# A cross-network tower on one core: block products in two 64-row halves, two blocks at a time

## The chip, the cores and the metric

The kernel runs on one core of one Trainium2 chip. The time is the device time of one launch in microseconds (us). One core of its engines is at work: TensorE (PE, with PEld for its weight loads), VectorE (DVE), ScalarE (ACT), GpSimd (POOL) and the DMA queue of SyncE (SP).

## What is computed

```python
e = jnp.stack([tbl_0[ids[:, 0]], ..., tbl_39[ids[:, 39]]], axis=1)   # 1024 samples x 40 fields x 16
x = e
for k in (k0, k1, k2):                                  # 128 outputs each
    x = jnp.einsum('bhd,bmd,ohm->bod', x, e, k)
    outputs.append(jnp.sum(x, axis=-1))
z = jnp.concatenate(outputs, axis=1)                    # 1024 x 384
h = jnp.concatenate([z, dense_ctx], axis=1)             # 1024 x 400
h = jnp.maximum(h @ W_top1 + b_top1, 0.0)
h = jnp.maximum(h @ W_top2 + b_top2, 0.0)
y = h @ W_top3
```

All is in float32. Of the third layer only the sum over the 16 dimensions d is needed. So the kernel never forms that layer: for each sample it takes the product of the second layer's result x2 (128 x 16) with e (16 x 40), and multiplies these products G by k2.

## The kernel before

**Tiling.** A column is one (sample, dimension) pair. 512 columns (32 samples) are a quad, and there are 32 quads. 128 columns (8 samples) are a block, so a quad has 4 blocks and there are 128 blocks. 16 blocks (128 samples) are a tile. The first quad is loaded in two units of 256 columns, so the unit v of quad n is n + 1.

**Layer 1** (`layer1`, L466): the field rows are multiplied with shifted copies of themselves by VectorE (`pair`, L679, four steps a quad, one operand copied to PSUM by ScalarE's `copy_first`), and seven float32 products of 120 rows by 512 columns add up in the PSUM bank `x1_ps`. ScalarE takes the high part of the result (`take_x1`, L585), VectorE the low part (L684) and the sum over d (`take_z1`, L689, which counts `z1_out`).

**Layer 2** (`layer2`, L487 to L489): for each block ten chunks, and for each chunk three products of 128 x 128 by 512 columns in the fp32r type (high x high, high x low, low x high). Half of the chunks (A) go to `y_act` and are scaled on ScalarE (`scale_chunk`, L596) and added up on GpSimd (`add_chunk`, L431); the other half (V) go to `y_dve` and are scaled and added on VectorE (`sum_chunk`, L711). `merge` (L723) adds the partial sums to `x2`. The factors are the scalars `ec`, the field values turned by TensorE (`scalars`, L457, four transposes of 40 rows into `g_ps`) and copied out by ScalarE (`take_scalars`, L579).

**Block product** (`gram`, L498): for each block one float32 product of `x2` (128 rows x 128) with the block-diagonal `ebd` (128 rows x 8 samples x 41), which `place_diagonal` (L344) writes with eight DMAs a quad. The result has 328 columns in `g_ps`. The rows 16 b to 16 b + 15 of `ebd` are nonzero for sample b alone. ScalarE copies it to `G` (`take_gram`, L605). After every 16 blocks, layer 3 (L508) makes 40 products of `k2` with `G` into the same bank, in five parts of eight, and ScalarE takes the sum out (`take_z`, L613).

Each float32 product appears in the trace as two matmuls and two weight loads (x256 for 128 block products); an fp32r product and a transpose appear as one.

**The order** is written out by hand. TensorE, ScalarE and VectorE all run the same loop over blocks b and slots u, ten slots a block, one chunk a slot. Even slots are V chunks, odd slots A chunks. What is not a chunk has a place in this loop: `GRAM_AT` = 2 and `GRAM_LAG` = 2 (the product of block b stands in block b + 2, slot 2, on TensorE, and in slot 4 on ScalarE), `L3_AT`, `Z_AT`, and `FRONT`, whose numbers are slots from the start of the ten-slot blocks of the quad before (a negative one is earlier still). In a slot TensorE runs the chunk, then the block product, then the layer 3 part, then the scalars or layer 1. Two rings bound how far TensorE may run ahead: two `y_act` banks, three `y_dve` banks. All eight PSUM banks are in use: two `y_act`, three `y_dve`, `x1_ps`, `g_ps`, `f_ps`.

The SP queue runs, for each quad n: the load of quad n + 2 (after layer 1 of quad n), `place_diagonal(n + 1)` (after its `ec` and after the block products of quad n - 1), the store of quad n + 3 (after GpSimd's gathers).

Of the kernel before, what the change touches and what calls it, by code (L numbers as in the profile page):

```python
# [64 lines left out]
def slots():  # L65

    out, at = [], 0
    for b in range(BLOCKS):
# [4 lines left out]
        for u in range(size):  # L73
# [5 lines left out]
            else:  # L79
# [12 lines left out]

FRONT = {'first': (-33,), 'pair': (-25, -17, -6, 2), 'layer1': (-6, -2, 5, 6, 11, 16, 20), 'scalars': (6,), 'ec': (10,), 'x1_high': (20,), 'x1_low': (22,), 'z1': (28,)}
FRONT_OF_2 = {"first": (1,), "pair": (3, 6, 9, 11), "layer1": (9, 11, 13, 15, 17, 19, 20), "scalars": (5,),
              "ec": (6,), "x1_high": (21,), "x1_low": (22,), "z1": (24,)}
FRONT_OF_3 = {"first": (-8,), "pair": (-6, -2, 2, 6), "layer1": (1, 3, 6, 9, 13, 17, 19), "scalars": (-4,),
              "ec": (-3,), "x1_high": (20,), "x1_low": (21,), "z1": (24,)}
FRONT_OF_4 = {"first": (-17,), "pair": (-15, -10, -5, 2), "layer1": (-4, 0, 5, 7, 11, 16, 20), "scalars": (6,),
              "ec": (10,), "x1_high": (20,), "x1_low": (22,), "z1": (28,)}
FRONT_OF_5 = {"first": (-26,), "pair": (-23, -16, -6, 2), "layer1": (-6, -2, 5, 6, 11, 16, 20), "scalars": (6,),  # L100
              "ec": (10,), "x1_high": (20,), "x1_low": (22,), "z1": (28,)}

# [21 lines left out]
for _name in FRONT:  # L124
    for _v in range(1, len(UNITS)):
        for _i in range(len(FRONT[_name])):
            STEPS_AT.setdefault(place(_name, _i, _v), []).append((_name, _i, _v))


def front_steps(b, u):  # L130
    return STEPS_AT.get((b, u), ())


def cin_tower(nc, e_rows, e_half, dense_t, ids, base, table, w1, b1, w2, b2, w3, k0_first, k0_second, k1_t, k2_t, out):
# [5 lines left out]
    with ExitStack() as ctx:  # L140
        def sb(name, shape, dt=F32):
            return ctx.enter_context(nc.sbuf_tensor(name, shape, dt))
# [169 lines left out]
        def _(sp):  # L312
# [127 lines left out]
        def _(pe):  # L440
# [8 lines left out]
            def scalars(v):  # L449
                n, at, cols = UNITS[v]  # L450
                pe.wait_ge(first_in[lane(v, 2)], loaded_count(v))
                if v:
                    b, u = place("scalars", 0, v)
                    grams = max(b + (u >= GRAM_AT) - GRAM_LAG, 0)
                    wait_g_ps(v, grams, max(grams - 1, 0) // TB)
                for j in range(at // P, (at + cols) // P):
                    ins = nc.tensor.transpose(g_ps[:, j * M:(j + 1) * M], rotated[n % 2][0:M, FIRST, j * P:(j + 1) * P],  # L457
                                              ident[0:M, 0:M])
# [31 lines left out]

            def gram(b):
                n = b // JB
                pe.wait_ge(x2_ready, b + 1)
                if b % JB == 0:
                    pe.wait_ge(placed[n % 2], placed_count(n))
                units = 1 + sum((b + GRAM_LAG, GRAM_AT) > place("scalars", 0, v) for v in range(1, len(UNITS)))
                wait_g_ps(units, b, b // TB)
                nc.tensor.matmul(g_ps[:, 0:BB * M1], x2[b % 2][:], ebd[n % 2][:, b % JB, :, :].rearrange("p b m -> p (b m)"),  # L498
                                 start=True, stop=True).then_inc(g_done, 1)

            def layer3(t, part):
                if part == 0:
                    pe.wait_ge(g_out, (t + 1) * TB)
# [15 lines left out]
            for b in range(BLOCKS):  # L519
                for u, chunk in enumerate(SLOTS[b]):  # L520
                    if chunk is not None:
                        layer2(*chunk)
                    if u == GRAM_AT and b >= GRAM_LAG:
                        gram(b - GRAM_LAG)
                    if b >= TB and (b % TB, u) in L3_AT:
                        layer3(b // TB - 1, L3_AT[b % TB, u])
                    for name, i, v in front_steps(b, u):
                        if name == "scalars":
                            scalars(v)
                        elif name == "layer1":  # L530
                            layer1(v, i)
            for b in range(BLOCKS - GRAM_LAG, BLOCKS):
                gram(b)
            for part in range(len(L3_AT)):
# [29 lines left out]
        def _(act):  # L564
# [7 lines left out]
            def take_scalars(v):  # L572
                n, at, cols = UNITS[v]
                act.wait_ge(scalars_turned, v + 1)
                if n >= 4:
                    act.wait_ge(acc_step, block_count(JB * (n - 3) - 1))
                    act.wait_ge(placed[n % 2], placed_count(n - 4))
                first, end = at // P, (at + cols) // P
                nc.scalar.copy(ec[n % 4][:, first:end, :], g_ps[:, first * M:end * M].rearrange("p (j m) -> p j m", m=M))\  # L579
                    .then_inc(ec_ready, 1)  # L580
# [18 lines left out]

            def take_gram(b):  # L600
                act.wait_ge(g_done, b + 1)
                k = b % TB
                if k == 0 and b:
                    act.wait_ge(z3_done, b // TB)
                nc.scalar.copy(G[:, :, k * BB:(k + 1) * BB],  # L605
                               g_ps[:, 0:BB * M1].rearrange("p (b m) -> p m b", m=M1)).then_inc(g_out, 1)

            def take_z(t):
                samples = slice(t * P, (t + 1) * P)
                act.wait_ge(g_out, (t + 1) * TB)  # L610
# [18 lines left out]
            for b in range(BLOCKS):  # L629
                for u, chunk in enumerate(SLOTS[b]):  # L630
                    if chunk is not None and chunk[0] == "A":
                        scale_chunk(*chunk[1:])
                    if u == G_AT and b >= GRAM_LAG:
                        take_gram(b - GRAM_LAG)
                    if b >= TB and (b % TB, u) == Z_AT:
                        take_z(b // TB - 1)
                    for name, i, v in front_steps(b, u):
# [4 lines left out]
                        elif name == "x1_high":  # L642
                            take_x1(v)
            for b in range(BLOCKS - GRAM_LAG, BLOCKS):
                take_gram(b)

# [23 lines left out]
        def _(dve):  # L670
# [45 lines left out]
            def merge(b):  # L716
                dve.wait_ge(acc_step, block_count(b))
                if b >= 2:
                    dve.wait_ge(g_done, b - 1)
# [3 lines left out]
                nc.vector.tensor_reduce(x2[b % 2][:], terms.rearrange("p k o -> p o k"), AX.X, ALU.add)\  # L723
                    .then_inc(x2_ready, 1)
# [35 lines left out]

            dve.wait_ge(g_done, BLOCKS)
            lows = list(zip(operands, operands_hi, operands_lo)) + [
# [64 lines left out]
```

## Time and profile before

| | |
|---|---|
| median of 3 runs | 1332.97 us (1332.7 to 1337.54) |
| profiled execution, its own time | 1336.19 us |
| its span, first to last instruction | 1334.4 us |
| granted TensorE clock, mean | 0.993 of full |
| TensorE busy | 1286.0 us, 96% |
| VectorE / ScalarE / GpSimd busy | 1019.3 / 833.1 / 972.7 us |
| matmuls | 5482 |

Busy time of TensorE counts pipelined instructions whose ends are modelled, so the length of a piece of work is better read from the starts of what stands before and behind it.

### The profile page before, as it was taken

Reading aid. Unit: us, or ns where it says so; the run is one execution under the profiler, and the core shown is the slowest. Engines: PE = TensorE matmul, PEld = TensorE weight load, DVE = VectorE, ACT = ScalarE, POOL = GpSimd, SP = SyncE. Lnnn points to the kernel's source line nnn. Section 1 sums busy time; section 2 is a strip of 40 time slices with the busy share of each in tenths; the row PEclk is TensorE's granted clock in tenths of the full one; section 3 lists DMA queues with packets and bytes.
Section 4 is the critical chain, followed back from the end, with each engine's and each line's share of the span. In section 5 each row is a group of like instructions: output and inputs, shape, how many; then the busy total and the mean of one; then the engine's idle time right before and its main releaser. Section 6 shows DMA issues by size and latency. Waiting matters only on the chain.

```text
span 1334.4 us, 20762 instructions
## 1 busy us (share of the span) xinstructions
PE 1286.0 (96%) x5482; PEld 966.8 (72%) x5482; DVE 1019.3 (76%) x2924; ACT 833.1 (62%) x2861; POOL 972.7 (73%) x846
## 2 busy tenths in 40 slices
PE   2999999999999999999999999999999999999988
PEld 1676777777777777777777777777777777777866
DVE  4777885888868886788858888688867888588853
ACT  3566664666656665666646666566756667466832
POOL 7778985888868886688858888688866888555710
PEclk9899999999999999999999999999999999999989
DMA  6623331333312223232213333122222322120000
GB/s 178 152 67 74 89 69 39 68 69 67 67 25 53 66 66 69 65 68 55 51 36 68 69 67 67 31 53 60 66 68 66 68 60 48 34 66 21 26 0 1
DMA packets 130114, 81.17 MB, mean 61 GB/s; under 512 B 91131, under 2 KB 98811, under 8 KB 129868
## 3 DMA queue, kind: packets, MB, share of 16 engines
q1 hardware_dynamic: 119606, 77.08, 23.7%
q0 software_dynamic: 10240, 2.64, 3.1%
q8 instruction: 44, 0.72, 0.2%
q14 instruction: 74, 0.61, 0.2%
q10 hardware_dynamic: 150, 0.12, 0.0%
HBM read 73.23 MB, written 3.94 MB: 58 GB/s over the span
## 4 chain that ended last, share of the span: by engine, by line
PE 92%; DMA 2%; POOL 2%; ACT 1%; DVE 1%; issue 1%; SPq 0%; POOLq 0%; DVEq 0%
PE x_ps L466 14%; PE y_act L487 11%; PE y_act L488 11%; PE y_act L489 11%; PE y_dve L487 10%; PE y_dve L488 10%; PE y_dve L489 10%; PE g_ps L508 6%; PE g_ps L498 5%; POOL partial L431 1%; DMA ebd<-ec 1%; ACT scaled L596 1%; PE g_ps L457 1%; POOL e L391 1%; DMA rotated<-e_half 1%
## 5 line engine op out<-in xcount | busy, mean ns | idle before, releaser
L596 ACT ACTIVATE scaled<-y_act,ec 128x128 f32<-128x128 f32 x2572 | 734.9, 372 | 401.3 <-PE y_act L489 395.1
L711 DVE SCALAR_TENSOR_TENSOR partial<-y_dve,ec,partial 128x128 f32<-128x128 f32 x2528 | 701.7, 342 | 253.4 <-PE y_dve L489 231.2
L431 POOL TENSOR_TENSOR partial<-partial,scaled 128x512 f32<-128x512 f32 x387 | 499.7, 1291 | 102.4 <-ACT scaled L596 78.1
L391 POOL DMA_INDIRECT e<-in_table,ids_all x320 | 306.2, 957 | 56.4 <-issue 23.3
L487 PE MATMUL y_act<-k1h,x1h 128*128 128x512 f32 x643 | 336.4, 523 | 1.8 <-issue 1.7
L487 PE MATMUL y_dve<-k1h,x1h 128*128 128x512 f32 x637 | 279.0, 438 | 2.2 <-DVE partial L711 1.2
L431 POOL TENSOR_TENSOR partial<-scaled 128x512 f32<-128x512 f32 x128 | 164.8, 1287 | 139.6 <-ACT scaled L596 132.0
L488 PE MATMUL y_act<-k1l,x1h 128*128 128x512 f32 x643 | 253.1, 394 | 0.0
L489 PE MATMUL y_act<-k1h,x1l 128*128 128x512 f32 x643 | 252.0, 392 | 0.0
L488 PE MATMUL y_dve<-k1l,x1h 128*128 128x512 f32 x637 | 249.4, 392 | 0.0
L489 PE MATMUL y_dve<-k1h,x1l 128*128 128x512 f32 x637 | 249.0, 391 | 0.0
L466 PE MATMUL x_ps<-rotated,k0s 120*128 120x512 f32 (+1 forms) x462 | 232.0, 587 | 0.9 <-DVE rotated L679 0.9
L487 PEld LDWEIGHTS y_act<-k1h,x1h 128*128 128x128 f32 x643 | 121.0, 188 | 60.5 <-issue 31.8
L488 PEld LDWEIGHTS y_act<-k1l,x1h 128*128 128x128 f32 x643 | 121.5, 189 | 54.2 <-issue 29.1
L487 PEld LDWEIGHTS y_dve<-k1h,x1h 128*128 128x128 f32 x637 | 119.9, 188 | 43.9 <-DVE partial L711 16.4
L488 PEld LDWEIGHTS y_dve<-k1l,x1h 128*128 128x128 f32 x637 | 119.8, 188 | 40.0 <-issue 16.9
L679 DVE TENSOR_TENSOR rotated<-f_ps,rotated 120x1024 f32<-120x1024 f32 (+2 forms) x132 | 138.2, 1050 | 5.4 <-DMA rotated<-e_rows 2.8
L723 DVE TENSOR_REDUCE x<-partial 128x128 f32<-128x512 f32 (+1 forms) x128 | 140.8, 1100 | 0.0
L489 PEld LDWEIGHTS y_act<-k1h,x1l 128*128 128x128 f32 x643 | 120.8, 188 | 26.9
L489 PEld LDWEIGHTS y_dve<-k1h,x1l 128*128 128x128 f32 x637 | 119.7, 188 | 25.6
L498 PE MATMUL g_ps<-ebd,x 128*128 128x328 f32 x256 | 94.0, 449 | 14.9 <-ACT z L613 6.9
L466 PEld LDWEIGHTS x_ps<-rotated,k0s 120*128 120x128 f32 x462 | 88.1, 193 | 19.8 <-issue 1.9
(123 smaller groups left out, 548.3 us busy)
## 6 DMA issues: line engine op xcount, KB each, us to landing
rotated<-e_rows SPq DMA_DIRECT2D x93, 560.0 KB
rotated<-e_rows SPq DMA_DIRECT2D x93, 80.0 KB
e<-in_table,ids_all POOLq DMA_INDIRECT x320, 2.9
ebd<-ec SPq DMA_DIRECT2D x256, 10.0 KB
G<-in_k_t SPq DMA_DIRECT2D x5, 512.0 KB, 8.4
k<-in_k_t SPq DMA_DIRECT2D x1, 2560.0 KB, 17.5
e_rows<-e SPq DMA_DIRECT2D x31, 80.0 KB, 2.4
rotated<-e_half SPq DMA_DIRECT2D x6, 280.0 KB
```

Of the source, the lines that this page charges most:

```text
L391: pool.indirect_dma_start(e[n % 3][:, g * D:(g + 1) * D], None, table, bass.IndirectOffsetOnAxis(ap=ids_all[:, n, g:g + 1], axis=0))\
L431: nc.gpsimd.tensor_tensor(into, first, scaled[:, i % RING, :], ALU.add).then_inc(sum_step, 1)
L466: nc.tensor.matmul(x1_ps[:, at:at + cols], k0s[:, g, :], rotated[n % 2][0:GP, g, at:at + cols], start=(g == 0), stop=(g == GROUPS - 1)).th ...
L487: nc.tensor.matmul(dst[:], hi, k1h[:, cols], start=True, stop=False)
L488: nc.tensor.matmul(dst[:], hi, k1l[:, cols], start=False, stop=False)
L489: nc.tensor.matmul(dst[:], lo, k1h[:, cols], start=False, stop=True).then_inc(ready, 1)
L498: nc.tensor.matmul(g_ps[:, 0:BB * M1], x2[b % 2][:], ebd[n % 2][:, b % JB, :, :].rearrange("p b m -> p (b m)"), start=True, stop=True).the ...
L508: ins = nc.tensor.matmul(g_ps[:, 0:P], k2[:, m * P:(m + 1) * P], G[:, m, :], start=(m == 0), stop=(m == M - 1))
L596: ins = nc.scalar.activation(scaled[:, i % RING, k * P:(k + 1) * P], y_act[i % YA][:, k * P:(k + 1) * P], ACT.Copy, scale=ec[n % 4][:, j, ...
L679: nc.vector.tensor_tensor(rows, own, rows, ALU.mult).then_inc(pair_ready, 1)
L711: nc.vector.scalar_tensor_tensor(out=into, in0=y_dve[i % YD][:, k * P:(k + 1) * P], scalar=ec[n % 4][:, j, m:m + 1], in1=into if c else su ...
L723: nc.vector.tensor_reduce(x2[b % 2][:], terms.rearrange("p k o -> p o k"), AX.X, ALU.add)\
```

## The change

Block products are made for two blocks at a time (`GB` = 2, 64 calls instead of 128). Each block's product becomes two: rows 0 to 63 (samples 0 to 3) into `g_ps`, rows 64 to 127 (samples 4 to 7) into `x1_ps`, 164 columns each. The turned scalars move to the columns from 328 on in `g_ps`, and from quad 3 on they stand in the same slot as a block product, ahead of it. Layer 1, its readers and its pairs get other places, so that no layer 1 sum is open in `x1_ps` while a block product uses it. The layer 3 parts and `take_z` get other places too.

```diff
-FRONT = {'first': (-33,), 'pair': (-25, -17, -6, 2), 'layer1': (-6, -2, 5, 6, 11, 16, 20), 'scalars': (6,), 'ec': (10,), 'x1_high': (20,), 'x1_low': (22,), 'z1': (28,)}
+FRONT = {"first": (-38,), "pair": (-30, -22, -13, -4), "layer1": (1, 3, 5, 7, 8, 10, 11), "scalars": (17,),
+         "ec": (17,), "x1_high": (12,), "x1_low": (13,), "z1": (14,)}
...
-GRAM_LAG, GRAM_AT, G_AT, MERGE_AT, MERGE_LATE_AT = 2, 2, 4, 1, 4
-L3_AT = {(1, 6): 0, (1, 7): 1, (1, 8): 2, (1, 9): 3, (2, 0): 4}
-Z_AT = (2, 1)
+GB = 2
+GRAMS = BLOCKS // GB
+HALF = P // 2
+HB = BB // 2
+TURNED_AT = GB * HB * M1
+MERGE_AT, MERGE_LATE_AT = 1, 4
+
+GRAM_PLACES = [(GB * n + 3, 7) for n in range(GRAMS - 1)]
+GRAM_PLACES[0:2] = (4, 6), (6, 7)
+GRAM_AT = {at: n for n, at in enumerate(GRAM_PLACES)}
+L3_AT = {(2, 1): 0, (2, 2): 1, (2, 3): 2, (2, 4): 3, (2, 5): 4}
+Z_AT = (2, 6)
...
-        x2 = [sb(f"x2{i}", [P, P]) for i in range(2)]
+        x2 = [sb(f"x2{i}", [P, P]) for i in range(2 * GB)]
...
-                    sp.wait_ge(g_done, JB * (n - 1))
+                    sp.wait_ge(g_done, JB // GB * (n - 1))
...
                 if g == 0 and v:
                     pe.wait_ge(z1_out, v)
+                    grams = grams_before(place("layer1", 0, v))
+                    if grams:
+                        pe.wait_ge(g_out, grams)
...
-            def gram(b):
...
-                nc.tensor.matmul(g_ps[:, 0:BB * M1], x2[b % 2][:], ebd[n % 2][:, b % JB, :, :].rearrange("p b m -> p (b m)"),
-                                 start=True, stop=True).then_inc(g_done, 1)
+            def gram(n):
+                last = GB * n + GB - 1
+                pe.wait_ge(x2_ready, last + 1)
+                pe.wait_ge(placed[last // JB % 2], placed_count(last // JB))
...
+                pe.wait_ge(z1_out, units)
+                for i in range(GB):
+                    b = GB * n + i
+                    for half, bank in enumerate((g_ps, x1_ps)):
+                        rows, samples = slice(half * HALF, (half + 1) * HALF), slice(half * HB, (half + 1) * HB)
+                        ins = nc.tensor.matmul(bank[:, i * HB * M1:(i + 1) * HB * M1], x2[b % (2 * GB)][rows, :],
+                                               ebd[b // JB % 2][rows, b % JB, samples, :].rearrange("p b m -> p (b m)"),
+                                               start=True, stop=True)
+                ins.then_inc(g_done, 1)
...
             def take_scalars(v):
                 n, at, cols = UNITS[v]
                 act.wait_ge(scalars_turned, v + 1)
+                if v and place("scalars", 0, v) in GRAM_AT:
+                    act.wait_ge(g_done, GRAM_AT[place("scalars", 0, v)] + 1)
...
-                nc.scalar.copy(G[:, :, k * BB:(k + 1) * BB],
-                               g_ps[:, 0:BB * M1].rearrange("p (b m) -> p m b", m=M1)).then_inc(g_out, 1)
+                into = G[:, :, first:first + GB * BB].rearrange("p m (i h b) -> p h i b m", i=GB, h=2)
+                for half, bank in enumerate((g_ps, x1_ps)):
+                    ins = nc.scalar.copy(into[:, half], bank[:, 0:GB * HB * M1].rearrange("p (i b m) -> p i b m", i=GB, m=M1))
+                ins.then_inc(g_out, 1)
```

`take_gram(n)` now stands on ScalarE in the same slot as `gram(n)` on TensorE. The last product (blocks 126 and 127) stands behind the loop on both. `merge` waits for the block product four blocks back instead of two. The places of the first quads (`FRONT_OF_2` to `FRONT_OF_5`) move in the same way as `FRONT`; those of the second half unit and of quad 1 stay.

## Rows read from the trace of the kernel before

**Rows 1.** The page, part 1: busy time, share of the span, instructions.

```profile
PE 1286.0 (96%) x5482; PEld 966.8 (72%) x5482; DVE 1019.3 (76%) x2924; ACT 833.1 (62%) x2861; POOL 972.7 (73%) x846
```

**Rows 2.** The page, part 4: the chain that ended last, by engine.

```profile
PE 92%; DMA 2%; POOL 2%; ACT 1%; DVE 1%; issue 1%; SPq 0%; POOLq 0%; DVEq 0%
```

**Rows 3.** Timeline of TensorE in the steady part: start us, length us, what.

```profile
700.04 0.39 PE L489 MATMUL y_act<-k1h,x1l 128*128 128x512 f32 x1
...
702.08 0.39 PE L489 MATMUL y_dve<-k1h,x1l 128*128 128x512 f32 x1
702.31 0.71 PE L498 MATMUL g_ps<-ebd,x 128*128 128x328 f32 x2
...
703.10 0.40 PE L488 MATMUL y_act<-k1l,x1h 128*128 128x512 f32 x1
...
715.46 0.39 PE L489 MATMUL y_dve<-k1h,x1l 128*128 128x512 f32 x1
...
716.64 0.44 PE L457 MATMUL g_ps<-ident,rotated 40*128 40x40 f32 x4
...
717.34 0.40 PE L488 MATMUL y_act<-k1l,x1h 128*128 128x512 f32 x1
...
752.96 0.44 PE L457 MATMUL g_ps<-ident,rotated 40*128 40x40 f32 x4
```

**Rows 4.** The chain that ended last in order of time: layer 1, layer 3.

```profile
142.97 0.86 PE x_ps L466 x2
...
682.40 1.78 PE g_ps L508 x16
```

**Rows 5.** Timeline of TensorE in the dense layers, around products of 16 rows.

```profile
1293.63 0.40 PE L560 MATMUL y_act<-split_late,k1h 128*128 128x512 f32 x1
...
1294.53 0.39 PE L560 MATMUL y_act<-k1l,k1h 16*128 16x512 f32 x1
...
1295.41 0.39 PE L560 MATMUL y_act<-split_late,k1h 128*128 128x512 f32 x1
```

**Rows 6.** Timeline of the weight loads: at 16-row products and at the transposes.

```profile
1293.96 0.18 PEld L558 LDWEIGHTS y_act<-k1h 16*128 16x128 f32 x1 [0.36 <-issue]
1294.07 0.18 PEld L559 LDWEIGHTS y_act<-k1h,k1l 16*128 16x128 f32 x1
...
716.63 0.32 PEld L457 LDWEIGHTS g_ps<-ident,rotated 40*128 40x128 f32 x4 [0.76 <-issue]
```

**Rows 7.** Who waited for whom: us in total, times, longest.

```profile
PE g_ps L498 <- ACT z L613: 6.9, 7, 1.0
...
PE g_ps L498 <- DMA ebd<-ec: 3.0, 1, 3.0
...
DVE rotated L679 <- DMA rotated<-e_rows: 2.8, 1, 2.8
```

**Rows 8.** Timeline of VectorE: a chunk, a merge, a low part, a pair.

```profile
1254.93 1.13 DVE L711 SCALAR_TENSOR_TENSOR partial<-y_dve,ec,partial 128x128 f32<-128x128 f32 x4 [0.24 <-PE y_dve L489]
1255.97 1.06 DVE L723 TENSOR_REDUCE x<-partial 128x128 f32<-128x512 f32 x1
1256.95 1.11 DVE L711 SCALAR_TENSOR_TENSOR partial<-y_dve,ec,partial 128x128 f32<-128x128 f32 x4
...
732.47 0.68 DVE L684 TENSOR_TENSOR x1l<-x_ps,x1h 128x512 fp32r<-128x512 f32 x1
733.07 1.22 DVE L679 TENSOR_TENSOR rotated<-f_ps,rotated 120x1024 f32<-120x1024 f32 x1
```

**Rows 9.** The end of the loop: TensorE, ScalarE, and the granted clock (0.50) by windows.

```profile
1278.58 1.46 PE L498 MATMUL g_ps<-ebd,x 128*128 128x328 f32 x2 [1.66 <-DVE x L723]
...
1280.08 0.43 ACT L605 COPY G<-g_ps 128x328 f32<-128x328 f32 x1 [2.69 <-PE g_ps L498]
...
1275.00:1280.00 5.00, 2.88 (x4) 1.00 (x4) 3.49 (x10) 0.43 (x1) 0.00 (x0) 0.50 0.00 0
```

**Rows 10.** Waits of the SP queue: us in total, times, longest.

```profile
SPq L327 <- DMA e<-in_table,ids_all: 461.4, 32, 25.0
```

More of the change, by code:

```diff
@@ L90 @@
 GATHERS_AT = [min((QUADS - 2) * EACH, 3 + i // 2 + min(i // 10, EACH - 3)) for i in range(len(A_LIST) + 1)]
-FRONT = {'first': (-33,), 'pair': (-25, -17, -6, 2), 'layer1': (-6, -2, 5, 6, 11, 16, 20), 'scalars': (6,), 'ec': (10,), 'x1_high': (20,), 'x1_low': (22,), 'z1': (28,)}
[L94 to L101, printed above, removed]
+FRONT = {"first": (-38,), "pair": (-30, -22, -13, -4), "layer1": (1, 3, 5, 7, 8, 10, 11), "scalars": (17,),
+         "ec": (17,), "x1_high": (12,), "x1_low": (13,), "z1": (14,)}
+FRONT_OF_2 = {"first": (1,), "pair": (3, 6, 9, 11), "layer1": (9, 11, 13, 15, 17, 19, 20), "scalars": (4,),
+              "ec": (5,), "x1_high": (21,), "x1_low": (22,), "z1": (23,)}
+FRONT_OF_3 = {"first": (-8,), "pair": (-6, -2, 2, 6), "layer1": (1, 3, 5, 7, 8, 10, 11), "scalars": (-3,),
+              "ec": (-3,), "x1_high": (12,), "x1_low": (13,), "z1": (14,)}
+FRONT_OF_4 = {**FRONT, "first": (-17,), "pair": (-15, -11, -7, -2)}
+FRONT_OF_5 = {**FRONT, "first": (-26,), "pair": (-24, -18, -11, -4)}
 FRONT_OF_HALF = {"first": ((0, 5),), "pair": ((0, 6), (0, 7), (0, 8), (0, 9)),
@@ L127, with grams_before @@
             STEPS_AT.setdefault(place(_name, _i, _v), []).append((_name, _i, _v))
+def grams_before(at):
+    return sum(gram < at for gram in GRAM_PLACES)
 def front_steps(b, u):
@@ L452, in scalars @@
                 if v:
-                    b, u = place("scalars", 0, v)
-                    grams = max(b + (u >= GRAM_AT) - GRAM_LAG, 0)
-                    wait_g_ps(v, grams, max(grams - 1, 0) // TB)
+                    grams = grams_before(place("scalars", 0, v))
+                    wait_g_ps(v, grams, max(grams - 1, 0) // (TB // GB))
                 for j in range(at // P, (at + cols) // P):
-                    ins = nc.tensor.transpose(g_ps[:, j * M:(j + 1) * M], rotated[n % 2][0:M, FIRST, j * P:(j + 1) * P],
+                    ins = nc.tensor.transpose(g_ps[:, TURNED_AT + j * M:TURNED_AT + (j + 1) * M], rotated[n % 2][0:M, FIRST, j * P:(j + 1) * P],
                                               ident[0:M, 0:M])
@@ L489, in layer2 @@
                 nc.tensor.matmul(dst[:], lo, k1h[:, cols], start=False, stop=True).then_inc(ready, 1)
-            def gram(b):
[L492 to L497, printed above, removed]
-                nc.tensor.matmul(g_ps[:, 0:BB * M1], x2[b % 2][:], ebd[n % 2][:, b % JB, :, :].rearrange("p b m -> p (b m)"),
-                                 start=True, stop=True).then_inc(g_done, 1)
+            def gram(n):
+                last = GB * n + GB - 1
+                pe.wait_ge(x2_ready, last + 1)
+                pe.wait_ge(placed[last // JB % 2], placed_count(last // JB))
+                at = GRAM_PLACES[n] if n < len(GRAM_PLACES) else (BLOCKS, 0)
+                wait_g_ps(1 + sum(at > place("scalars", 0, v) for v in range(1, len(UNITS))), n, GB * n // TB)
+                units = 1 + sum(at > place("layer1", GROUPS - 1, v) for v in range(1, len(UNITS)))
+                assert units == 1 + sum(at > place("layer1", 0, v) for v in range(1, len(UNITS)))
+                pe.wait_ge(z1_out, units)
[7 more added lines that the diff above has]
+                ins.then_inc(g_done, 1)
             def layer3(t, part):
                 if part == 0:
-                    pe.wait_ge(g_out, (t + 1) * TB)
+                    pe.wait_ge(g_out, (t + 1) * TB // GB)
+                    at = GRAM_PLACES[(t + 1) * TB // GB - 1] if t < TILES - 1 else (BLOCKS, 0)
+                    pe.wait_ge(ec_ready, 1 + sum(at >= place("scalars", 0, v) for v in range(1, len(UNITS))))
                     if t == 0:
@@ L522, in _ @@
                         layer2(*chunk)
-                    if u == GRAM_AT and b >= GRAM_LAG:
-                        gram(b - GRAM_LAG)
+                    for name, i, v in front_steps(b, u):
+                        if name == "scalars":
+                            scalars(v)
+                    if (b, u) in GRAM_AT:
+                        gram(GRAM_AT[b, u])
                     if b >= TB and (b % TB, u) in L3_AT:
@@ L527, in _ @@
                     for name, i, v in front_steps(b, u):
-                        if name == "scalars":
-                            scalars(v)
-                        elif name == "layer1":
+                        if name == "layer1":
                             layer1(v, i)
-            for b in range(BLOCKS - GRAM_LAG, BLOCKS):
-                gram(b)
+            gram(GRAMS - 1)
             for part in range(len(L3_AT)):
@@ L578, in take_scalars @@
                 first, end = at // P, (at + cols) // P
-                nc.scalar.copy(ec[n % 4][:, first:end, :], g_ps[:, first * M:end * M].rearrange("p (j m) -> p j m", m=M))\
+                nc.scalar.copy(ec[n % 4][:, first:end, :], g_ps[:, TURNED_AT + first * M:TURNED_AT + end * M]
+                               .rearrange("p (j m) -> p j m", m=M))\
                     .then_inc(ec_ready, 1)
@@ L598, in scale_chunk, with take_gram @@
                 ins.then_inc(scaled_ready, 1)
[L600 to L604, printed above, removed]
-                nc.scalar.copy(G[:, :, k * BB:(k + 1) * BB],
-                               g_ps[:, 0:BB * M1].rearrange("p (b m) -> p m b", m=M1)).then_inc(g_out, 1)
+            def take_gram(n):
+                act.wait_ge(g_done, n + 1)
+                first = GB * n % TB * BB
+                if first == 0 and n:
+                    act.wait_ge(z3_done, GB * n // TB)
+                into = G[:, :, first:first + GB * BB].rearrange("p m (i h b) -> p h i b m", i=GB, h=2)
+                for half, bank in enumerate((g_ps, x1_ps)):
+                    ins = nc.scalar.copy(into[:, half], bank[:, 0:GB * HB * M1].rearrange("p (i b m) -> p i b m", i=GB, m=M1))
+                ins.then_inc(g_out, 1)
             def take_z(t):
                 samples = slice(t * P, (t + 1) * P)
-                act.wait_ge(g_out, (t + 1) * TB)
+                act.wait_ge(g_out, (t + 1) * TB // GB)
                 nc.scalar.copy(z[1][:, samples], G[:, M, :])
@@ L632, in _ @@
                         scale_chunk(*chunk[1:])
-                    if u == G_AT and b >= GRAM_LAG:
-                        take_gram(b - GRAM_LAG)
+                    if (b, u) in GRAM_AT:
+                        take_gram(GRAM_AT[b, u])
                     if b >= TB and (b % TB, u) == Z_AT:
@@ L643, in _ @@
                             take_x1(v)
-            for b in range(BLOCKS - GRAM_LAG, BLOCKS):
-                take_gram(b)
+            take_gram(GRAMS - 1)
             act.wait_ge(late_in, LATE)
@@ L717, in merge @@
                 dve.wait_ge(acc_step, block_count(b))
-                if b >= 2:
-                    dve.wait_ge(g_done, b - 1)
+                if b >= 2 * GB:
+                    dve.wait_ge(g_done, (b - 2 * GB) // GB + 1)
                 if b < LATE_SUMS:
@@ L722, in merge @@
                 terms = partial[:, b % 2, 0:2 * MC if b < LATE_SUMS else MC, :]
-                nc.vector.tensor_reduce(x2[b % 2][:], terms.rearrange("p k o -> p o k"), AX.X, ALU.add)\
+                nc.vector.tensor_reduce(x2[b % (2 * GB)][:], terms.rearrange("p k o -> p o k"), AX.X, ALU.add)\
                     .then_inc(x2_ready, 1)
@@ L758, in _ @@
             merge(BLOCKS - 1)
-            dve.wait_ge(g_done, BLOCKS)
+            dve.wait_ge(g_done, GRAMS)
             lows = list(zip(operands, operands_hi, operands_lo)) + [
```

## The prediction

> **What bounds the kernel.** I read the page first. TensorE is busy for 96% of the span, VectorE for 76%, GpSimd for 73%, ScalarE for 62% [rows 1], and of the chain that ended last 92% is TensorE's own work [rows 2]. The timeline then shows the same spacing over and over: nine fp32r products take 702.08 - 700.04 = 2.04 us, 0.227 each, and from one set of turned scalars to the next, a quad later, it is 752.96 - 716.64 = 36.32 us [rows 3]. So in the loop time is what TensorE's queue costs, and only two things change it: work on that queue, and waits on that queue.
>
> The cost of an inserted piece is the distance between what stands before and behind it, less the ordinary products between. A block product: 703.10 - 702.08 = 1.02, less two products of 0.227, is 0.57 us, or 0.285 for each of its two passes of 328 columns, so 0.14 for a pass of 164. The four transposes, with one layer 1 product of 0.86 [rows 4] beside them: 717.34 - 715.46 = 1.88, less 0.86 and 0.45, is 0.57 us [rows 3]. Four transposes of 40 columns stream for very little, and their weight loads follow one another by 0.06 us (0.32 for four, one alone 0.14) [rows 6]. So 4 x 0.06 = 0.24 is their work, and about 0.33 is something else.
>
> **What that something is** shows in the dense layers, where products of 16 rows stand between products of 128. Three products take 0.90 us on the way in and 0.88 on the way out [rows 5], where 0.68 is the ordinary distance: 0.22 to go to fewer rows, 0.20 to come back, 0.42 a visit. The weight load of the first short product starts only when the array has run empty, and the next load follows 0.11 later [rows 6], so a weight load lasts 0.11 and is hidden otherwise. The Trainium skill (TensorEngine Tiling, Key Properties) says that changing the tiling mode drains TensorE. That agrees with the rows; by the rule, too, each visit to a half-array product pays, which speaks against this change.
>
> **The change part by part.**
>
> *Block products.* Before, two blocks cost 2 x 0.57 = 1.14 us. Now a visit has four products of 64 rows by 164 columns, eight passes of 0.14, plus 0.42 for going in and out (it is on the path, nothing hides it). Ideally the halves run side by side, since they use different rows and different banks. No row shows two row halves at once, so I bound it. Below: all eight passes in pairs, 4 x 0.14 = 0.57. Above: all in sequence, 8 x 0.14 = 1.12, say 1.14. Between: passes start in order, and a product's two passes share the same rows, so only the second pass of one half overlaps the first of the next; the eight passes take five stretches, 0.70. I take 0.70: the operands and banks are laid out so that neighbours do not conflict, and the order of the code gives just this overlap. The visit then costs 0.70 + 0.42 = 1.12 against 1.14, nothing gained. Of the 64 visits about 60 are on the path (the first three lie where others bound, the last is in the tail): 60 x -0.02 = -1.2 us. A visit pays only if the passes take under 0.72.
>
> *Turned scalars.* From quad 3 on, 29 times, the transposes (40 rows) stand directly ahead of a block product of 64 rows, so both share one visit. That needs 40 rows to count as the same setting as 64, which I assume. Left is their work of 0.24: 29 x (0.24 - 0.57) = -9.6 us.
>
> *Layer 3.* Seven times the block product behind layer 3 waited 1.0 us for `take_z`, together 6.9 us [rows 7], because the last part stands in slot (2, 0), `take_z` in (2, 1) and the product in (2, 2). Now the parts end in (2, 5), `take_z` is in (2, 6), and the next user of `g_ps` in (3, 7), 11 slots or 7.5 us later. The wait goes: -6.9 us. Nothing is late in its place; layer 3 in (2, 1) stands four slots (2.7 us) behind the block product in (1, 7), whose two copies need 2 x 0.43 us of ScalarE [rows 9].
>
> *Layer 1* keeps its seven products of 0.86, so the move itself costs nothing. It adds two waits. Its first product (offset 1) waits for the copy of the block product at offset -3, four chunks (2.7 us) earlier; the copies of 0.9 us fit. And the block product at offset 17 waits for `z1_out`, whose place is 14. Behind it on TensorE's queue is all of layer 2, so VectorE must be in time. Count from the start of the chunk in slot 10. TensorE reaches the block product after chunks 10 to 17 and two layer 1 products: 8 x 0.68 + 2 x 0.86 = 7.2, plus 0.3 for the transposes, 7.5 us. VectorE begins chunk 10 at 0.9 and has chunk, pair of the next quad, merge, chunk, low part, chunk, z1: 3 x 1.04 + 1.2 + 0.98 + 0.60 + 0.68 = 6.6, so 7.5 us (starts to starts, z1 taken as the low part) [rows 8]. A tie. In slots 0 to 9 it has slack, since layer 1 slows TensorE there. I put 1 us for the sum, bounds 0 and 8 (0.3 for each of 26 quads).
>
> *ScalarE and the other queues.* 64 x 2 copies of 328 elements replace 128 of 328; the write into `G` now strides. ScalarE has 500 us to spare [rows 1] and the copies have the slack above, so nothing. If the cover went, a doubled copy would still be hidden. SP: `place_diagonal` starts five slots later (offset 17 instead of 12), but behind it the queue waits for GpSimd's gathers, 461 us in 32 times [rows 10], so store and load stay where they are. `copy_first` asks for a load five slots earlier; the only late `e_rows` load of the whole trace is one in the head [rows 7], so I take no wait, at most five slots (3.4 us) once. More `x2` buffers only loosen `merge`.
>
> *Head.* The first block product waited 3.0 us for `ebd` [rows 7] and is now two blocks later. But layer 1 of quad 1 stands directly behind it, whose pair on VectorE waited 2.8 us for its load [rows 7]; that is late next. I take -1 us, bounds 0 and -4.
>
> *Tail.* After the last merge, TensorE ran one block product in 1.46 us and ScalarE one copy in 0.43, with the granted clock at 0.50 of full, the 1.2 GHz level, after TensorE had mostly waited [rows 9]. Now both blocks wait there: five stretches of 0.28 instead of two of 0.55 (+0.3), and a second copy (+0.4). +0.8 us with the way in.
>
> **Sum:** -1.2 - 9.6 - 6.9 + 1 - 1 + 0.8 = -16.9 us. Against the profiled execution of 1336.2 us (its span is 1334.4) that is 1319.3; this execution lies 3.2 us over the median of 1333.0, so I predict 1316 us.
>
> **Rivals.** All keep the other terms (-15.7 together) and differ in the passes.
> - *Weight loads in line* (0.25). If each of the eight loads of 0.11 must follow the last also between halves, the four starts that should overlap come later: 0, 0.14, 0.22, 0.36, 0.44, 0.58, 0.66, 0.80, end 0.94. A visit is 1.36, 60 x 0.22 = +13.2, sum -2.5: 1330.5. For it: loads never overlap in this trace [rows 6]. Against: here they go to different rows.
> - *No overlap* (0.20). The halves run one after the other, 1.14 + 0.42 = 1.56 a visit, 60 x 0.42 = +25.2, sum +9.5: 1342.5, slower. It decides from the point at which the passes take over 0.98 us, where visits eat all other gains. For it: no two products overlap anywhere in this trace. The Trainium skill (TensorEngine Tiling, Key Properties) says that different tiles can load weights and multiply in parallel, which speaks against it and against the first rival; no run here shows it yet.
> - *All in pairs* (0.08). Passes 0.57, visit 0.99, 60 x -0.15 = -9: 1308.
> - *Bare loads* (0.04). If in halves a weight load is not hidden behind the same rows' pass, each pass costs 0.25, a visit 2.3, +70 us: 1387. In whole-array products the loads are hidden: sixteen passes of layer 3 take 1.78 us, 0.11 each [rows 4]. The Trainium skill (TensorE: Matmul & The Clock Gate, Part 3) says that weight loads overlap running matmuls only when the row group differs; the rows of layer 3 contradict it for the whole array.
> - *The tie is lost* (0.03): the wait for `z1_out` costs 1 us a quad, +26 us, because VectorE is later at slot 10 than I count: 1341.
>
> That leaves 0.40 for the forecast. Its own range is 1308 to 1324 (z1 wait, head, 0.3 either way in the shared visit's work).
>
> **Range and chances.** About 0.5%, 6.7 us, is what a measurement can tell from no change. Faster: the forecast, all in pairs, and a fifth of the loads-in-line case, 0.53. Same: the rest of that case, and a little of its neighbours, 0.25. Slower: no overlap, bare loads, lost tie, 0.22 after what I gave to same. The range goes from all in pairs to the lower half of no overlap, 1305 to 1342, leaving out some 0.17.
>
> **What would show it.** Right: 4 x 64 products of 164 columns; a visit (last product before to second product behind, less 0.45) of 1.12 us without transposes, 1.36 with them; the second half's first pass starting together with the first half's second pass; no wait for `take_z`; layer 2's spacing still 0.227; a quad period of about 35.9. Wrong: passes spaced 0.14 with none starting together (no overlap), starts by the 0.11 of loads, a wait of L498 for VectorE's z1, or the four transposes still costing 0.57 beside the product (40 rows are another setting than 64).

## The result, and the profile after

The changed kernel takes 1323.95 us (median of 6 runs, 1319.33 to 1325.19) against 1333.62 us for the kernel before (6 runs): a ratio of 0.9914, with a 95% interval of 0.99 to 0.9927. It is 9.7 us faster. The profiled execution took 1323.4 us, its span 1321.7.

The page after, its part 1 and the first line of its chain (part 4), beside [rows 1] and [rows 2]:

```profile
PE 1266.3 (96%) x5738; PEld 955.0 (72%) x5738; DVE 1009.3 (76%) x2924; ACT 881.9 (67%) x2861; POOL 974.3 (74%) x846
...
PE 63%; DMA 18%; DVE 6%; POOL 6%; issue 4%; SPq 2%; ACT 1%; POOLq 0%; DVEq 0%
```

TensorE is as full as before, but the chain is another one. It was 92% TensorE; now 18% of it is DMA. ScalarE is 49 us busier with the same number of instructions.

First a visit of the block products, in the timeline of TensorE (start us, length us, what), one without transposes and one with them; it answers to the products and transposes of [rows 3].

```profile
272.81 0.39 PE L505 MATMUL y_act<-k1h,x1l 128*128 128x512 f32 x1
273.13 0.40 PE L520 MATMUL g_ps<-ebd,x 64*128 64x164 f32 x1
273.14 0.40 PE L520 MATMUL x_ps<-ebd,x 64*128 64x164 f32 x1
273.38 0.30 PE L520 MATMUL g_ps<-ebd,x 64*128 64x164 f32 x1
273.38 0.30 PE L520 MATMUL x_ps<-ebd,x 64*128 64x164 f32 x1
273.51 0.30 PE L520 MATMUL g_ps<-ebd,x 64*128 64x164 f32 x1
...
274.23 0.40 PE L504 MATMUL y_dve<-k1l,x1h 128*128 128x512 f32 x1
```
```profile
257.98 0.39 PE L505 MATMUL y_act<-k1h,x1l 128*128 128x512 f32 x1
258.30 0.44 PE L470 MATMUL g_ps<-ident,rotated 40*128 40x40 f32 x4
258.55 0.40 PE L520 MATMUL x_ps<-ebd,x 64*128 64x164 f32 x1
258.57 0.52 PE L520 MATMUL g_ps<-ebd,x 64*128 64x164 f32 x2
...
259.64 0.39 PE L504 MATMUL y_dve<-k1l,x1h 128*128 128x512 f32 x1
```

In the first visit every pass of the lower half (`g_ps`) starts with the same pass of the upper half (`x_ps`), within 0.01 us. The eight passes need four stretches. In the visit with transposes the first passes of the two halves start 0.02 us apart, and the upper one, which stands behind in the code, is first. Less two ordinary products (0.45), a visit is 274.23 - 272.81 - 0.45 = 0.97 us, and with the transposes 1.66 - 0.45 = 1.21, so 0.24 for them. The weight loads go two by two as well:

```profile
273.13 0.18 PEld L520 LDWEIGHTS g_ps<-ebd,x 64*128 64x128 f32 x1 [0.35 <-issue]
273.14 0.18 PEld L520 LDWEIGHTS x_ps<-ebd,x 64*128 64x128 f32 x1
273.24 0.19 PEld L520 LDWEIGHTS g_ps<-ebd,x 64*128 64x128 f32 x1
273.25 0.19 PEld L520 LDWEIGHTS x_ps<-ebd,x 64*128 64x128 f32 x1
```

Then the waits (us in total, times, longest). The wait for `take_z` [rows 7] is gone. These three are new or have grown:

```profile
DVE rotated L709 <- DMA rotated<-e_rows: 13.3, 13, 2.2
...
PE g_ps L520 <- DVE z L719: 10.3, 11, 2.1
...
ACT f_ps L596 <- DMA rotated<-e_rows: 7.4, 8, 1.9
```

The chain in order of time shows how they hang together, in the quad with the longest wait, with VectorE's own line for the pair behind it:

```profile
608.85 2.37 DMA e<-in_table,ids_all
...
615.56 0.31 SPq L321
...
617.47 13.13 DMA rotated<-e_rows
...
631.84 1.07 DVE x L753
...
635.58 0.61 DVE z L719
636.32 0.37 PE g_ps L520
```
```profile
630.70 1.23 DVE L709 TENSOR_TENSOR rotated<-f_ps,rotated 120x1024 f32<-120x1024 f32 x1 [2.18 <-DMA rotated<-e_rows]
```

The load of the next quad starts to be issued at 615.56 and has landed at 630.6. VectorE was free for the first pair at 630.70 - 2.18 = 628.5. Behind the pair, in one queue, stand the merge, two chunks, the low part and z1, and TensorE stands at its block product until z1 has come. VectorE asks for the pair 13.0 us after the start of the load, and the load takes 15.0. In the kernel before, a pair of the loop came 17.5 to 19.6 us after the start of its load, mostly about 18.6, and the loads took 13.7 to 15.6 us, from the first issue to the last landing in the trace: 3 to 6 us to spare. In the changed kernel the loads take as long (13.3 to 15.0), but in the quads without layer 3 VectorE asks after 12.4 to 14.4 us. From the kernel before, the SP queue and VectorE in one quad:

```profile
742.92 2.30 SPq L307 DMA_DIRECT2D rotated<-e_rows  x6
```
```profile
761.58 1.21 DVE L679 TENSOR_TENSOR rotated<-f_ps,rotated 120x1024 f32<-120x1024 f32 x1
```

Shortly after that wait of 2.1 us eight fp32r products stand 0.41 to 0.43 us apart instead of 0.23, 1.6 us in all, and the window has a lower granted clock (0.79): for these products it is the 1.2 GHz level. So this wait is paid for twice. Of the three longest waits of the loop it is the only one in this trace: behind those of 1.87 us (ending at 909.01) and 1.79 us (at 1136.47) the products stand 0.23 apart, and the granted clock is 1.00. The windows around the first two (the number ahead of the last two is the clock), and TensorE in the first:

```profile
635.00:640.00 5.00, 3.68 (x17) 2.94 (x18) 4.10 (x13) 2.14 (x7) 2.06 (x2) 0.79 0.05 4
905.00:910.00 5.00, 3.13 (x21) 2.29 (x20) 4.90 (x15) 2.65 (x10) 4.36 (x4) 1.00 0.02 2
```
```profile
638.71 0.63 PE L505 MATMUL y_act<-k1h,x1l 128*128 128x512 f32 x1
639.14 0.63 PE L503 MATMUL y_dve<-k1h,x1h 128*128 128x512 f32 x1
```

The tail, TensorE and ScalarE, beside [rows 9]: from the last block product to layer 3 it was 1280.57 - 1278.58 = 1.99 us and is 1267.51 - 1264.69 = 2.82. The passes take no longer: the first copy starts 1.51 us after the first pass, where it was 1.50. The two copies take 1.31 us, where the one took 0.49.

```profile
1264.69 0.64 PE L520 MATMUL g_ps<-ebd,x 64*128 64x164 f32 x1 [6.51 <-DVE x L753]
...
1266.20 0.71 ACT L636 COPY G<-g_ps 128x328 f32<-128x328 f32 x1 [6.70 <-PE x_ps L520]
1266.72 0.74 ACT L636 COPY G<-x_ps 128x328 f32<-128x328 f32 x1
...
1267.51 11.69 PE L534 MATMUL g_ps<-G,k 128*128 128x128 f32 x80 [1.35 <-ACT G L636]
```

And ScalarE's copies, grouped, which were 0.43 each in [rows 9] (count | busy us, mean ns):

```profile
L636 ACT COPY G<-x_ps 128x328 f32<-128x328 f32 x64 | 52.9, 827 | 0.0
L636 ACT COPY G<-g_ps 128x328 f32<-128x328 f32 x64 | 49.1, 767 | 20.6 <-PE x_ps L520 20.4
```

### The profile page after: what moved, and what is told of

It reads as the page before. It is cut to its first block, busy times and chain, and to the rows that moved or that the text cites. A ratio compares the mean times of both kernels' runs of the same rounds, so it can differ in the third digit from the quotient of the medians.

```text
span 1321.7 us, 21251 instructions
## 1 busy us (share of the span) xinstructions
PE 1266.3 (96%) x5738; PEld 955.0 (72%) x5738; DVE 1009.3 (76%) x2924; ACT 881.9 (67%) x2861; POOL 974.3 (74%) x846
## 4 chain that ended last, share of the span: by engine, by line
PE 63%; DMA 18%; DVE 6%; POOL 6%; issue 4%; SPq 2%; ACT 1%; POOLq 0%; DVEq 0%
DMA rotated<-e_rows 11%; PE x_ps L482 9%; PE y_dve L503 8%; PE y_act L503 7%; PE y_dve L504 7%; PE y_act L504 7%; PE y_dve L505 7%; PE y_act L505 7%; PE g_ps L534 6%; POOL partial L445 4%; DMA e<-in_table,ids_all 3%; DVE partial L741 3%; DMA e_rows<-e 3%; PE g_ps L520 2%; SPq L321 2%
## 5 line engine op out<-in xcount | busy, mean ns | idle before, releaser
L741 DVE SCALAR_TENSOR_TENSOR partial<-y_dve,ec,partial 128x128 f32<-128x128 f32 x2528 | 694.0, 341 | 237.5 <-PE y_dve L505 195.0
L503 PE MATMUL y_dve<-k1h,x1h 128*128 128x512 f32 x637 | 319.5, 502 | 2.5 <-DVE partial L741 1.5
L503 PE MATMUL y_act<-k1h,x1h 128*128 128x512 f32 x643 | 281.6, 438 | 2.2 <-issue 2.2
L709 DVE TENSOR_TENSOR rotated<-f_ps,rotated 120x1024 f32<-120x1024 f32 (+2 forms) x132 | 138.5, 1052 | 16.4 <-DMA rotated<-e_rows 13.3
L504 PEld LDWEIGHTS y_act<-k1l,x1h 128*128 128x128 f32 x643 | 121.5, 189 | 37.7 <-issue 15.6
L534 PEld LDWEIGHTS g_ps<-G,k 128*128 128x128 f32 x640 | 79.4, 197 | 4.8 <-ACT G L636 1.8
```

The lines of the kernel that those rows point to most:

```text
L503: nc.tensor.matmul(dst[:], hi, k1h[:, cols], start=True, stop=False)
L504: nc.tensor.matmul(dst[:], hi, k1l[:, cols], start=False, stop=False)
L709: nc.vector.tensor_tensor(rows, own, rows, ALU.mult).then_inc(pair_ready, 1)
L741: nc.vector.scalar_tensor_tensor(out=into, in0=y_dve[i % YD][:, k * P:(k + 1) * P], scalar=ec[n % 4][:, j, m:m + 1], in1=into if c else su ...
```

## The experiments

The theory was this. TensorE's own work fell by more than forecast, and a late load gives most of that back: load, pair, z1, block product. The main rival: VectorE has too much between slots 10 and 14 anyway, and would be late with the load in time.

**e1_gathers.** GpSimd's gathers get further ahead, so that store and load of a quad come earlier.

```diff
-GATHERS_AT = [min((QUADS - 2) * EACH, 3 + i // 2 + min(i // 10, EACH - 3)) for i in range(len(A_LIST) + 1)]
+GATHERS_AT = [min((QUADS - 2) * EACH, 3 + i // 2 + min(i // 10, EACH + 1)) for i in range(len(A_LIST) + 1)]
```

> The changed kernel with GpSimd's gathers running up to four further ahead (their lead grows to 11 instead of 7), nothing else. Late loads: in the changed kernel the first pair of a quad waits for e_rows (13.3 us in 13 times), everything VectorE does behind it slips, and the block product waits for z1 (10.3 us in 11 times). If the load is the cause, store and load move about 5 us forward, both waits go to nearly nothing, and the time falls by the 10.3 us and some 3 us of lowered clock, to 1310 to 1314 us. Full VectorE queue: if the three chunks, pair, merge, low part and z1 between slots 10 and 14 are by themselves too long, the waits for z1 stay at 5 us or more and the time stays above 1318 us.

Measured: 1307.27 us (1306.79 to 1307.65), ratio to the kernel before 0.9792 (0.9775 to 0.9809). That is 16.7 us less than the changed kernel, more than expected. In the loop neither the pair nor the block product waits any more. The store now follows `place_diagonal` at once (SP queue):

```profile
632.86 5.07 SPq L358 DMA_DIRECT2D ebd<-ec  x8
637.97 2.06 SPq L341 DMA_DIRECT2D e_rows<-e  x2
642.00 2.30 SPq L321 DMA_DIRECT2D rotated<-e_rows  x6
```

The pair now comes about 18 us or more after the start of its load. So VectorE's queue is short enough when the load is in time. The full-queue rival falls. One more suspect falls with it: VectorE's waits for GpSimd's sums had grown from 16.1 us to 40.9, but they are 45.3 here, in a kernel that is 16.7 us faster.

**e2_pairs.** The other way round: the load stays where it is, the pairs go back. The first is at its old distance, the others near it (they were at -17, -6 and 2).

```diff
-FRONT = {"first": (-38,), "pair": (-30, -22, -13, -4), ...
+FRONT = {"first": (-38,), "pair": (-25, -18, -11, -4), ...
```

> The changed kernel with the pairs of quads 6 and later at the old distance, -25, -18, -11, -4 instead of -30, -22, -13, -4: the first pair stands behind z1 of the quad before and not between its chunks. Late loads and full queue both say that the wait for z1 goes: about 1310 us, no wait of the block product for VectorE, and less than 3 us of waits of the pairs for e_rows. If neither is the cause (a wait through GpSimd's sums, say), the wait for z1 stays near 10 us and the time near 1324 us.

Measured: 1307.99 us (1306.59 to 1310.18), ratio 0.9795 (0.9775 to 0.9814). No wait for z1 in the loop, none of a pair for its load; ScalarE's first copy still waits 6.8 us in 7 times, which costs nothing. Two different edits, which share only that the load comes before the pair asks for it, give the same time.

**e9_before_gathers.** The control: the edit of e1_gathers on the kernel before.

> The kernel before with the earlier gathers alone. Its pairs stand five slots later and none of them waited for a load in the loop, so the gathers should be worth nothing: 1332 to 1335 us. If the earlier gathers help by themselves (GpSimd ahead of its sums), it falls below 1328 us, and then not all that e1_gathers gained came from the late loads.

Measured: 1334.63 us, ratio 1.0008 (0.9996 to 1.002). Earlier gathers are worth nothing where no pair waits. All 16.7 us of e1_gathers are thus the cost of the late load in the changed kernel.

**e3_whole.** The halves undone, the places kept.

```diff
-                    for half, bank in enumerate((g_ps, x1_ps)):
...
+                    ins = nc.tensor.matmul((g_ps, x1_ps)[i][:, 0:BB * M1], x2[b % (2 * GB)][:],
+                                           ebd[b // JB % 2][:, b % JB, :, :].rearrange("p b m -> p (b m)"),
+                                           start=True, stop=True)
```

> The changed kernel with the halves undone and all places kept: two products of 128 rows by 328 columns a visit, block 0 of the two into g_ps, block 1 into x1_ps. If the halves are worth what the trace shows (0.97 us a visit against 1.14, and 0.33 us a quad for transposes that share the visit), a quad's own work on TensorE goes from 35.6 back to 36.3 us, 21 us in all, partly hidden in the waits for z1, which shrink since VectorE gets more time: 1328 to 1338 us. If the halves are worth nothing and the gain is that of the moved layer 3, it stays at 1322 to 1327 us.

ScalarE's two copies go back to whole blocks as well. Measured: 1336.15 us (1333.93 to 1339.86), ratio 1.0017 (1.0004 to 1.003). With whole products all the rest of the change is worth nothing: what the moved layer 3 gains goes into the wait for z1 (9.0 us in 12 times) and the tail. TensorE, a visit with transposes:

```profile
257.07 0.39 PE L505 MATMUL y_act<-k1h,x1l 128*128 128x512 f32 x1
257.39 0.44 PE L470 MATMUL g_ps<-ident,rotated 40*128 40x40 f32 x4
257.75 0.82 PE L518 MATMUL g_ps<-ebd,x 128*128 128x328 f32 x2
...
259.19 0.40 PE L504 MATMUL y_dve<-k1l,x1h 128*128 128x512 f32 x1
```

2.12 - 0.45 = 1.67 us, against 1.21 with halves.

**e7_whole_gathers.** The same with the gathers of e1_gathers, so that no late load blurs the comparison.

> The whole-row products of e3_whole with the earlier gathers of e1_gathers. Beside e1_gathers (1307 us) it shows what the halves are worth with the waits for z1 out of the way. By the trace a visit is 1.10 us instead of 0.97 and the transposes cost 0.57 instead of 0.24: 60 x 0.13 + 29 x 0.33 = 17 us, so 1324 to 1328 us. If the halves are worth only what after against e3_whole showed (12 us), 1319 us.

Measured: 1325.93 us (1323.77 to 1327.11), ratio 0.9933 (0.9917 to 0.995). Beside e1_gathers the halves are worth 18.7 us, with 17 expected. From the transposes of quad 5 to the last ones the two traces differ by 16.1.

**e4_order.** The four products in the order lower, lower, upper, upper.

```diff
-                for i in range(GB):
-                    b = GB * n + i
-                    for half, bank in enumerate((g_ps, x1_ps)):
+                for half, bank in enumerate((g_ps, x1_ps)):
+                    for i in range(GB):
+                        b = GB * n + i
```

> The changed kernel with the four products of a visit ordered lower, lower, upper, upper instead of lower, upper, lower, upper. If the array runs the two halves side by side only where neighbours in the queue use different rows, seven of the eight passes of 0.14 now stand one behind the other and a visit takes 1.35 to 1.5 us instead of 0.97: +23 to +30 us, less what the waits for z1 absorb, 1338 to 1352 us. If the engine finds the overlap by itself, in whatever order, the visit stays at 0.97 us and the time at 1324 us.

Measured: 1323.14 us (1321.47 to 1334.01), ratio 0.992 (0.99 to 0.9941), the changed kernel's time. The timeline of TensorE:

```profile
272.53 0.39 PE L505 MATMUL y_act<-k1h,x1l 128*128 128x512 f32 x1
272.85 0.40 PE L520 MATMUL g_ps<-ebd,x 64*128 64x164 f32 x1
272.86 0.40 PE L520 MATMUL x_ps<-ebd,x 64*128 64x164 f32 x1
273.09 0.30 PE L520 MATMUL g_ps<-ebd,x 64*128 64x164 f32 x1
273.11 0.30 PE L520 MATMUL x_ps<-ebd,x 64*128 64x164 f32 x1
...
273.95 0.40 PE L504 MATMUL y_dve<-k1l,x1h 128*128 128x512 f32 x1
```

In the code two lower products, four passes, stand ahead of the first upper one. The first upper pass still starts 0.01 us behind the first lower one, and the visit is 1.42 - 0.45 = 0.97 us. So over this distance the engine keeps the two row halves going side by side in either order. That passes start in order, as I had assumed, does not hold across halves. The trace does not show the order in the queue itself; that the edit reached the engine is seen only in the upper passes, which now trail the lower ones by 0.01 to 0.02 us instead of at most 0.01 (in visits without transposes).

**e8_scalars_apart.** e1_gathers with the transposes in a slot of their own.

```diff
-FRONT = {... "scalars": (17,),
-         "ec": (17,), ...
+FRONT = {... "scalars": (15,),
+         "ec": (15,), ...
```

> e1_gathers with the turned scalars of quads 4 and later in slot 15 and not in the block product's slot 17. If going to fewer rows and back costs 0.33 to 0.42 us each time, 28 visits more cost 9 to 12 us: 1316 to 1319 us, with the transposes at 0.57 us again. If the drain is not what the visits cost (the transposes' own loads, say), the time stays at 1307 us.

Measured: 1316.47 us (1315.86 to 1317.31), ratio 0.987 (0.9853 to 0.9886): 9.2 us more than e1_gathers, and 28 visits at 0.33 are 9.2. The loops of the two traces differ by 9.2 us too. TensorE:

```profile
253.50 0.39 PE L505 MATMUL y_act<-k1h,x1l 128*128 128x512 f32 x1
253.82 0.44 PE L470 MATMUL g_ps<-ident,rotated 40*128 40x40 f32 x4
...
254.52 0.40 PE L504 MATMUL y_dve<-k1l,x1h 128*128 128x512 f32 x1
```

1.02 - 0.45 = 0.57 us for the transposes alone again. A visit to fewer rows has a price of its own, and work of 40 and of 64 rows shares it.

**e6_l3.** The kernel before with layer 3 moved one slot forward and `take_z` with it.

```diff
-L3_AT = {(1, 6): 0, (1, 7): 1, (1, 8): 2, (1, 9): 3, (2, 0): 4}
-Z_AT = (2, 1)
+L3_AT = {(1, 5): 0, (1, 6): 1, (1, 7): 2, (1, 8): 3, (1, 9): 4}
+Z_AT = (2, 0)
```

> The kernel before with layer 3 alone moved: its parts in (1, 5) to (1, 9) and take_z in (2, 0), so that two chunks lie between take_z and the next block product. If the seven waits of 1.0 us for take_z are all that its old place cost, the time falls by 6 to 7 us, to 1326 to 1328 us, with no wait of the block product for z. If the copy of the last block product is then late for the first part, that much comes back as a wait of layer 3 for G, and the time stays above 1330 us.

Measured: 1328.81 us (1327.44 to 1333.28), ratio 0.9966 (0.9956 to 0.9976), 4.8 us less, where 6 to 7 were expected. The wait for z is gone, and a small one has come: layer 3 waits for the copy of the last block product.

```profile
PE g_ps L508 <- ACT G L605: 1.9, 8, 0.5
```

6.9 less about 1.4 that lies in the loop leaves 5.5, and a quad with layer 3 is 46.49 - 45.76 = 0.73 us shorter, 5.1 for seven. It was a wait that one slot could take away, without anything else of the change.

**e10_copies.** e1_gathers with ScalarE's copies nearly in the order of the kernel before: neighbouring samples innermost, four at a time instead of eight, in the write and in the read.

```diff
-                into = G[:, :, first:first + GB * BB].rearrange("p m (i h b) -> p h i b m", i=GB, h=2)
+                into = G[:, :, first:first + GB * BB].rearrange("p m (i h b) -> p h m i b", i=GB, h=2)
...
-...rearrange("p (i b m) -> p i b m", i=GB, m=M1))
+...rearrange("p (i b m) -> p m i b", i=GB, m=M1))
```

> e1_gathers with ScalarE's two copies of a block product made in the order of the kernel before (the eight neighbouring samples innermost in what is written), instead of field by field with a step of 512 bytes. In the trace the copies went from 0.45 to 0.77 and 0.83 us. If the order of writing is the cause, they go back to about 0.45 each and ScalarE's busy time falls by some 40 us; ScalarE has slack, so the time stays within 2 us of 1307. If the time falls by more, the copies were on the path.

Measured: 1307.56 us (1306.23 to 1309.07), ratio 0.9801 (0.9779 to 0.9823), no difference to e1_gathers. But the copies, grouped, are as short as they were:

```profile
L636 ACT COPY G<-x_ps 128x328 f32<-128x328 f32 x64 | 29.5, 460 | 0.0
L636 ACT COPY G<-g_ps 128x328 f32<-128x328 f32 x64 | 28.7, 448 | 10.1 <-PE x_ps L520 10.1
```

ScalarE's busy time is 844.6 us instead of 881.9 in the changed kernel. So the order made the copies longer; whether it was that of the write or that of the read, this edit does not tell. In the loop ScalarE's slack hid it. In the tail it did not: from the last block product to layer 3 it is 1251.44 - 1249.11 = 2.33 us here, against 2.82, half a microsecond that the medians cannot tell apart.

**e11_both.** All of it together: earlier gathers, the first copy at its old distance, the pairs as in e2_pairs, the copies as in e10_copies.

> The version put together: e1_gathers with the pairs and the first copy at their old distances (-25, -18, -11, -4 and -33) and the copies in the old order. If late loads were the only thing left, all three are enough by themselves and together give no more: 1305 to 1308 us. If waits are still hidden in e1_gathers, it comes below 1304 us.

Measured: 1306.05 us (1303.24 to 1306.91), ratio 0.9781 (0.9757 to 0.9806). It is not told apart from e1_gathers. With any one of the two edits the late load is fully repaired, and the version beats the kernel before by 29 us (1335.39 in the same runs) and the changed one by 18 us.

## Why the prediction was right, and where its reasons were not

The time, 1324 us, lies in the range, and 8 us over the 1316 predicted. But two steps were wrong, in opposite directions: the block products gained 8 us more than forecast, and a late load, put at nothing, cost 16.7. That the sum came near is luck: the first error alone gives about 1308 us and the second alone about 1332, nearly no gain, and the range of 1305 to 1342 is wide enough for both.

- **Block products.** Forecast: 0.70 for the passes, 1.12 us a visit, nothing gained. Measured: 0.97 a visit, the rival "all in pairs" (0.99), to which I gave 0.08. The failed sentence is "passes start in order": e4_order shows that they do not across halves. So 60 x (0.97 - 1.13) = -9.6 us instead of -1.2 (1.13 is 2 x 0.566, the 1.14 of the forecast before rounding). "Weight loads in line", "no overlap" and "bare loads" are excluded by the paired passes and loads. (The price of "bare loads" had a slip: eight passes of 0.25 and the 0.42 are 2.42 us a visit, not 2.3.) The rule of the Trainium skill (TensorEngine Tiling, Key Properties) that different tiles load and multiply in parallel agrees with the trace here.
- **Turned scalars.** Forecast -9.6 us, 29 times 0.33. Right: 1.21 - 0.97 = 0.24 us in the shared visit, and e8_scalars_apart gives the 0.33 back 28 times.
- **Price of a visit.** The 0.42 from the 16-row products was close: a visit of four stretches of 0.14 would be 0.56 + 0.42 = 0.98, and is 0.97.
- **Layer 3.** Forecast -6.9 us. The wait is gone after. The quad with layer 3 was 46.49 - 36.32 = 10.17 us longer than the others and is 9.00 longer in e1_gathers, 1.17 seven times, so 8 us. On the kernel before alone e6_l3 gives 4.8.
- **Layer 1 and z1.** Forecast +1 us, bounds 0 and 8. This is the step that failed most. The slots counted for VectorE were right: e1_gathers leaves the tie as it was and has no such wait. What failed is the sentence on the load, "I take no wait". I asked whether the trace of before had a late load in the loop; it had none, but I did not measure how early they came. The pairs had 3 to 6 us to spare there, mostly about 4 (18.6 - 14.5), and the change makes VectorE ask 4.7 us earlier after the start of the load (13.9 instead of 18.6): five slots, 3.4 us and more with layer 1 between them. What was left was smaller than what a load varies by. Price: 10.3 us of waits and, by e1_gathers, 16.7 us in all. In the loop, from the transposes of quad 5 to the last ones, the two traces differ by 14.4 us: the 10.3 of waits, 1.6 of lowered clock behind the longest, and most of the rest because a quad with a wait grows by about 0.2 us more than the wait (37.66 - 35.60 = 2.06 where it was 1.87). What this 0.2 is stays open. The clock varies between executions: the two of the changed kernel at 1319.3 and 1319.6 us had a mean of 0.993 and 0.994, the four from 1323.4 to 1325.2 one of 0.989 to 0.992.
- **Head.** Forecast -1 us, not measured: the transposes of quad 5 start at 213.1, 214.5 and 212.6 us in the changed kernel, e2_pairs and e4_order, which are nearly alike up to there.
- **Tail.** Forecast +0.8. Measured 2.82 - 1.99 = +0.8 up to layer 3, and layer 3 itself took 0.3 longer. The parts were others than forecast: nothing for the passes instead of +0.3, and +0.8 for the longer copies instead of +0.4.
- **ScalarE's copies.** I costed the striding write at nothing and said that even a doubled copy would be hidden. The copies went from 0.45 to about 0.80 and were hidden in the loop (e10_copies), but not in the tail, where they cost 0.5 us.

The sum, with the measured terms and nothing for the head: -9.6 - 9.6 - 8 + 1.2 = -26.0 from 1333.6 is 1307.6, which is e1_gathers (1307.3). The changed kernel is that plus the late load. The rival "the tie is lost" had the right place and, with 26 us, a price too high, and named the wrong reason for it.

## What to carry to other kernels

A step that is asked for earlier needs the slack of its input, not only the absence of a wait: read in the old trace when the transfer landed and when it was used, and subtract the shift. When a large gain on the bounding engine comes out small, look at the head of the chain of waits: here 18% DMA in a chain that had 2% named the transfer at once. And two matmuls on different halves of the rows, into different banks, ran for the price of one here, but each switch to fewer rows and back cost 0.33 to 0.42 us, so such work should be gathered in few visits.

## What the runs showed of the hardware that I had not expected

- Float32 products on rows 0 to 63 and 64 to 127 run side by side from one queue, passes and weight loads both, starts 0.01 us apart in a visit without transposes, and at most 0.02 when two products of the same half stand first in the code (e4_order).
- Transposes of 40 rows next to products of 64 rows took 0.24 us, and 0.57 in a slot of their own (e8_scalars_apart).
- After a wait of 2.1 us in the loop, eight products stood 0.41 to 0.43 us apart instead of 0.23, with the granted clock at 0.79 over the window of 5 us. After waits of 1.87 and 1.79 us it stayed at 1.00.
- ScalarE's copy of 328 elements took 0.45 us where four or eight neighbouring elements were written together and about 0.80 where each write was 512 bytes from the last, with the reads the other way round (e10_copies).
